# A second block product computed for two pairs at once by the second level of a Strassen-like scheme, half a couple later in the same PSUM banks, and first batches scaled by ScalarE

## The edit

In 13 of the 15 couples (all but the first and the last) product P3 of both pairs is taken out of the pairs and done together, as P2 already is, by seven quarter products R1 to R7 of six matmuls with 256 columns. R1, R6 and R7 run at the end of the odd pair, R2, R5, R3 and R4 in the next couple's even pair, in the banks that Q1 to Q7 used before; their results are added by VectorE to `u4`, kept for both pairs, and the first result halves are finished in the next even pair. The quarter operands need new sums, high halves and low halves (`add_quarters_r`, `high_sums_r`, `high_a22_r`, `low_sums_r`, `low_a22_r`). From the first couple on, the scaling of the first batch of a pair (`scale_even` on VectorE) is done by ScalarE in `scale_y`, and the low half of `h` of every even batch by GpSimd, no longer by VectorE. The order of the instructions of all engines is changed with it. The diff, cut to its core:

```diff
 
 COUPLED = (P1, P7, P6, P5, P3, P4)
+DEEP = (P1, P7, P6, P5, P4)
 Q1, Q2, Q3, Q4, Q5, Q6, Q7 = range(7)
 Q_ORDER = (Q1, Q2, Q6, Q7, Q5, Q4, Q3)
+R1, R2, R3, R4, R5, R6, R7 = range(7)
+R_ORDER = (R1, R6, R7, R2, R5, R3, R4)
+DEEP_COUPLES = range(1, 14)
 QS1, QS2, QS3, QS4, QA22 = range(5)
 QT1, QT2, QT3, QT4 = range(4)
 FIRST_COUPLED = 2
 A12_ODD = 8
+S4_ODD = 9
 ADDS = 5
...
+        def deep(p):
+
+            return p >= FIRST_COUPLED and couple(p) in DEEP_COUPLES
+
         def order_of(p):
 
-            return FIRST if p == 0 else STEADY if p < FIRST_COUPLED else COUPLED
+            return FIRST if p == 0 else STEADY if p < FIRST_COUPLED else DEEP if deep(p) else COUPLED
 
         def kinds_of(p, order):
 
-            return [k for k in order if k != P2 or not odd_of_couple(p)]
+            return [k for k in order if not odd_of_couple(p) or k != P2 and (k != P3 or not deep(p))]
+
+        def p3_of_even(p):
+
+            return (couple(p) + 1) % 2 if couple(p) else 0
+
+        def left_slot(p, k):
+
+            if k != P3 or p < FIRST_COUPLED:
+                return p % 2
+            return 1 - p3_of_even(p) if odd_of_couple(p) else p3_of_even(p)
+
+        def s4_place(p):
+
+            return S4_ODD if odd_of_couple(p) and deep(p) else S4
+
+        def u4_of(p):
+
+            return u4_odd if p % 2 else u4
 
         def a12_place(p):
 
@@ -247,7 +277,7 @@
 
         def place_in_z(p, of):
 
-            return a12_place(p) if of == A12 else of
+            return a12_place(p) if of == A12 else s4_place(p) if of == S4 else of
 
...
             return right[:, :, which // 2 * 2:which // 2 * 2 + 2, B12, ACROSS[which % 2]]
 
+        RIGHT_R = (right_r[0][:], right_r[1][:], right_r_last[:], right[:, :, 0:2, B21, ACROSS[1]])
+
+        def sums_r(part):
+
+            return sums_r_lo[:] if part else left[:, 1, P2].rearrange("p t (w n) -> p (t w) n", n=W4)
+
         NEXT_PLACE = {A11: (0, 0), A12: (0, 1), A21: (1, 0), A22: (1, 1)}
...
@@ -593,7 +650,9 @@
                 pool.affine_select(out=nmask[:, s, node], in_=nmask[:, s, node], compare_op=ALU.not_equal, fill=1.0, base=0,
                                    pattern=[[-1, P]], channel_multiplier=1).then_inc(nmask_ready, 1)
 
-            for b in range(4, FIRST_LOW):
+            for b in (4, *range(5, 6), *range(6, B, 2)):
+                if b >= 5:
+                    pool.wait_ge(y_done, b)
                 low_h(b, b % 2)
...
                     act.wait_ge(z_a11_ready, 1)
                 if k == P2 and p > FIRST_COUPLED:
                     act.wait_ge(q_done, q_count(p - 2, Q2))
+                elif k == P3 and p > FIRST_COUPLED and deep(p - 4 + p % 2 * 2):
+                    act.wait_ge(r_done, r_count(p - 4 + p % 2 * 2, R2))
+                elif k == P3 and p > FIRST_COUPLED:
+                    act.wait_ge(product_done, done_count(max(p - 3 + p % 2, 1), P3))
                 elif p >= 2:
...
+            def high_sums_r(p):
+
+                act.wait_ge(r_quarter_sums_ready, 4 * deep_before(p) + 4)
+                act.wait_ge(r_done, r_count(p, R1) - 1)
+                act.wait_ge(product_done, done_count(1, P2))
+                act.copy(sums_r(0), z_q[:]).then_inc(r_sums_hi_ready, 1)
+
+            def high_a22_r(p):
+
+                act.wait_ge(s_ready, 4 * p + 4)
+                act.wait_ge(r_done, r_count(p, R1) - 1)
+                act.copy(a22_r[:, 0], z[:, S4_ODD, W4:H]).then_inc(r_a22_hi_ready, 1)
 
             def keep_u1(p):
                 act.wait_ge(product_done, done_count(p, P1))
@@ -728,7 +804,9 @@
                 act.wait_ge(product_done, done_count(p, P5))
                 if p:
                     act.wait_ge(c22_summed, p)
-                act.copy(u4[:], bank(BANK_A)).then_inc(u4_ready, 1)
+                if p >= FIRST_COUPLED:
+                    act.wait_ge(r_added, ADDS * deep_before(p))
+                act.copy(u4_of(p)[:], bank(BANK_A)).then_inc(u4_ready, 1)
 
             high_fixed(2)
             high_fixed(3)
...
-            def scale_odd(b):
+            def scale_y(b):
 
                 p = b // 2
                 act.wait_ge(y_done, b + 1)
+                act.wait_ge(s_ready, 4 * p)
                 act.wait_ge(left_lo_ready, left_count(p - 1, P4, LO_ORDER))
                 for c in range(S):
-                    mul = act.activation(z[:, (A21, A22)[c // KS], c % KS * P:c % KS * P + P],
-                                         y_bank(b)[:, c * P:c * P + P], ACT.Copy, scale=dinv_y[:, c:c + 1])
+                    of = ((A11, a12_place(p)), (A21, A22))[b % 2][c // KS]
+                    mul = act.activation(z[:, of, c % KS * P:c % KS * P + P], y_bank(b)[:, c * P:c * P + P],
+                                         ACT.Copy, scale=dinv_y[:, c:c + 1])
                 mul.then_inc(y_ready, 1)
...
+            def deep_even_pair(p):
+
+                keep_u1(p)
+                high_fixed(2 * p + 3)
+                keep_u2(p)
+                scale_y(2 * p + 2)
+                high_a22(p + 1)
+                keep_u4(p)
+                high_left(p + 1, P1)
+                scale_y(2 * p + 3)
+                high_sums(p + 1)
+                high_next(p, (P7, P5, P6))
+                high_fixed(2 * p + 4)
+                high_a22_r(p + 1)
+                high_left(p + 1, P4)
+                high_sums_r(p + 1)
+
+            def deep_odd_pair(p):
+
+                keep_u1(p)
+                high_fixed(2 * p + 3)
+                keep_u2(p)
+                scale_y(2 * p + 2)
+                keep_u4(p)
+                high_fixed(2 * p + 4)
+                high_left(p + 1, P1)
+                scale_y(2 * p + 3)
+                high_next(p, HI_ORDER[1:])
+
+            high_next(0, HI_ORDER[2:])
...
+            def add_quarters_r(p):
+
+                first, second = (z[:, S4, w] for w in ACROSS)
+                other, last = (z[:, S4_ODD, w] for w in ACROSS)
+                n = 4 * deep_before(p)
+                dve.wait_ge(s_ready, 4 * p + 4)
+                dve.wait_ge(sums_lo_ready, couple(p) + 1)
+                dve.tensor_tensor(z_q[:, QS1], other, last, ALU.add).then_inc(r_quarter_sums_ready, 1)
+                dve.tensor_tensor(z_q[:, QS3], first, other, ALU.subtract).then_inc(r_quarter_sums_ready, 1)
+                dve.wait_ge(r_quarter_sums_ready, n + 1)
+                dve.tensor_tensor(z_q[:, QS2], z_q[:, QS1], first, ALU.subtract).then_inc(r_quarter_sums_ready, 1)
+                dve.wait_ge(r_quarter_sums_ready, n + 3)
+                dve.tensor_tensor(z_q[:, QS4], second, z_q[:, QS2], ALU.subtract).then_inc(r_quarter_sums_ready, 1)
+
+            def low_sums_r(p):
+
+                dve.wait_ge(r_sums_hi_ready, deep_before(p) + 1)
+                dve.wait_ge(r_quarter_sums_ready, 4 * deep_before(p) + 4)
+                dve.tensor_tensor(sums_r(1), z_q[:], sums_r(0), ALU.subtract).then_inc(r_sums_lo_ready, 1)
+
+            def low_a22_r(p):
+
+                dve.wait_ge(r_a22_hi_ready, deep_before(p) + 1)
+                dve.wait_ge(s_ready, 4 * p + 4)
+                dve.tensor_tensor(a22_r[:, 1], z[:, S4_ODD, W4:H], a22_r[:, 0], ALU.subtract).then_inc(r_a22_lo_ready, 1)
...
+            def add_r1(p):
+
+                dve.wait_ge(r_done, r_count(p, R1))
+                dve.wait_ge(u4_ready, p)
+                dve.wait_ge(c11_ready, p)
+                dve.tensor_tensor(bank(BANK_B)[:, left_], u4[:, left_], F_BANK[:, left_], ALU.add).then_inc(r_added, 1)
+
+            def add_r6_r7(p):
+
+                dve.wait_ge(r_done, r_count(p, R7))
+                dve.wait_ge(u4_ready, p + 1)
+                dve.wait_ge(c11_ready, p + 1)
+                dve.tensor_tensor(u4_odd[:], u4_odd[:], F_BANK, ALU.add).then_inc(r_added, 1)
+                dve.wait_ge(r_added, ADDS * deep_before(p) + 2)
+                dve.tensor_tensor(BANK_2[:, left_], u4_odd[:, left_], F_BANK[:, right_], ALU.add).then_inc(r_added, 1)
+
+            def add_r5(p):
+
+                dve.wait_ge(r_done, r_count(p, R5))
+                dve.tensor_tensor(bank(BANK_B)[:, right_], u4[:, right_], F_BANK[:, left_],
+                                  ALU.add).then_inc(r_added, 1)
+                dve.tensor_tensor(BANK_2[:, right_], u4_odd[:, right_], F_BANK[:, left_], ALU.add).then_inc(r_added, 1)
 
             def seed_e(p):
 
@@ -1219,6 +1412,12 @@
                 dve.wait_ge(q_done, q_count(p, Q4 if odd_of_couple(p) else Q3))
                 first_free(p)
                 dve.tensor_tensor(half(first_slot(p), 0), c11_bank(p), dinv_row[:, 0:H], ALU.mult).then_inc(c11_ready, 1)
+
+            def scale_c12(p):
+
+                dve.wait_ge(r_done, r_count(p, R4 if odd_of_couple(p) else R3))
+                first_free(p)
+                dve.tensor_tensor(half(first_slot(p), 1), c11_bank(p), dinv_row[:, H:N], ALU.mult).then_inc(c12_ready, 1)
 
...
-            def even_pair(p, more=True):
-
+            def even_pair(p):
+
+                if deep(p - 2):
```

(262 more changed lines are left out.)

41 lines of the change are left out of this document (23 added, 18 removed).

## What the kernel has to compute

```python
h = jnp.maximum(_layernorm(x, axis=-1), 0.0)
# from the batch average of h and the noise: a graph on the 1024 nodes, its 1024 x 1024
# edge weights W, and dinv = deg ** -0.5
Wn = dinv[:, None] * W * dinv[None, :]
xw = jnp.einsum('nbt,to->nbo', xp, weight)        # xp: h with the nodes first
out = jnp.einsum('sd,sbt->dbt', Wn, xw) + bias
return x + jnp.transpose(out, (1, 2, 0))
```

## Baseline

| | before |
|---|---|
| time, median of 3 (lowest to highest) | 829.02 us (828.65 to 829.21) |
| profiled execution: time / span | 829.9 us / 828.1 us |
| mean granted TensorE clock | 0.996 |
| PE busy over the span | 801.5 us (97%) |
| DVE busy over the span | 743.9 us (90%) |
| ACT busy over the span | 529.3 us (64%) |
| POOL busy over the span | 87.6 us (11%) |
| 400 to 500 us: PE / DVE / ACT / POOL busy | 100.00 / 91.96 / 62.34 / 0.00 us |
| 800 to 828 us: PE / DVE / ACT busy | 23.04 / 19.90 / 6.65 us |

### Its profile

How to read it: one execution, slowest core, us unless ns; L and a number is a source line. 1 busy time by engine, 2 the same in 40 slices (tenths; PEclk the granted TensorE clock), 3 DMA queues, 4 the chain that set the end, 5 groups by cost and what they waited for, 6 DMA issues and landing times.

```text
span 828.1 us, 13672 instructions
## 1 busy us (share of the span) xinstructions
PE 801.5 (97%) x5024; PEld 447.9 (54%) x5027; DVE 743.9 (90%) x1186; ACT 529.3 (64%) x865; POOL 87.6 (11%) x175
## 2 busy tenths in 40 slices
PE   2999999989999999999999999999999999999997
PEld 0444474545555555555555555555555555555553
DVE  6999877998998989898989898989898989898986
ACT  3888757986666656565656565656565656565650
POOL 3777571002000000000000000000000000000000
PEclk9999989999999999999999999999999999999999
DMA  8999930022214141414141414141414141414012
GB/s 335 420 420 420 428 161 1 2 77 102 103 52 153 51 153 52 153 53 153 51 153 52 153 52 153 52 153 51 154 51 154 52 153 51 153 52 154 26 77 102
DMA packets 29105, 110.52 MB, mean 133 GB/s; under 512 B 2920, under 2 KB 3056, under 8 KB 28016
## 3 DMA queue, kind: packets, MB, share of 16 engines
q1 hardware_dynamic: 28896, 109.66, 34.9%
q10 hardware_dynamic: 144, 0.00, 0.0%
HBM read 76.09 MB, written 33.56 MB: 132 GB/s over the span
## 4 chain that ended last, share of the span: by engine, by line
PE 91%; ACT 3%; DVE 3%; issue 2%; DMA 1%; POOL 0%; SPq 0%; DVEq 0%; ACTq 0%; POOLq 0%
PE ps L1561 60%; PE ps L1417 10%; PE ps L1594 8%; PE ps L1534 3%; PE ps L1535 3%; PE ps L1536 3%; PE ps L1482 1%; DMA x_most<-in_x_dram 1%; ACT edges_t L756 1%; ACT weights L744 1%; PE ps L1502 1%; ACT adj_t L737 0%; DVE result L1245 0%; DVE adj L975 0%; ACT squares L763 0%
## 5 line engine op out<-in xcount | busy, mean ns | idle before, releaser
L1561 PE MATMUL ps<-right,left 128*128 128x512 f16 x2328 | 518.5, 379 | 2.6 <-ACT u L725 0.7
L1561 PEld LDWEIGHTS ps<-right,left 128*128 128x128 f16 x2328 | 226.6, 98 | 258.3 <-ACT u L725 1.5
L697 ACT CAST left<-z 128x512 f16<-128x512 f32 x202 | 120.1, 617 | 136.2 <-DVE z L1087 67.5
L1130 DVE TENSOR_TENSOR left<-z,left 128x512 f16<-128x512 f32 x202 | 132.0, 685 | 0.9 <-ACT left L697 0.7
L652 ACT ACTIVATE h<-x,norms 128x1024 f32<-128x1024 f32 x62 | 76.8, 1239 | 44.9 <-DVE h_lo L1094 36.7
L1534 PE MATMUL ps<-w_hi,h_hi 128*128 128x128 f16 x496 | 86.3, 219 | 0.0
L1417 PE MATMUL ps<-x_most,ident 128*128 128x512 f32 x166 | 74.9, 613 | 11.7 <-ACT x_most L614 11.7
L1536 PE MATMUL ps<-w_hi,h_lo 128*128 128x128 f16 x496 | 86.3, 219 | 0.0
L1535 PE MATMUL ps<-w_lo,h_hi 128*128 128x128 f16 x496 | 86.3, 219 | 0.0
L1245 DVE SCALAR_TENSOR_TENSOR result<-result,bias_sb,x 128x1024 f32<-128x1024 f32 (+1 forms) x65 | 83.8, 1291 | 0.2
L818 ACT ACTIVATE z<-ps,dinv_y 128x128 f32<-128x128 f32 x240 | 65.1, 382 | 22.7 <-PE ps L1536 22.7
(11 more groups left out here) (179 smaller groups left out, 864.8 us busy)
## 6 DMA issues: line engine op xcount, KB each, us to landing
x<-in_x_dram SPq DMA_DIRECT2D x64, 512.0 KB, 5.2
out_dram<-result SPq DMA_DIRECT2D x63, 512.0 KB, 3.1
x_most<-in_x_dram SPq DMA_DIRECT2D x27, 1024.0 KB, 18.0
x_most<-in_L_gnn_gumbel_dram SPq DMA_DIRECT2D x8, 1024.0 KB, 20.9
x_end<-in_x_dram SPq DMA_DIRECT2D x4, 1024.0 KB, 19.0
x_most<-in_x_dram SPq DMA_DIRECT2D x2, 256.0 KB, 3.0
x_most<-in_x_dram SPq DMA_DIRECT2D x1, 512.0 KB, 6.1
dinv_row<-dinv_dram SPq DMA_DIRECT2D x1, 512.0 KB, 4.6
```

The source lines that it names most:

```text
L697: act.copy(left[:, parity, k, 0], z[:, place_in_z(p, of)]).then_inc(left_hi_ready, 1)
L1130: dve.tensor_tensor(left[:, parity, k, 1], z[:, place_in_z(p, LEFT[k])], left[:, parity, k, 0], ALU.subtract).then_inc(left_lo_ready, 1)
L1561: mm = pe.matmul(bank(BANK[k]), left[:, p % 2, k, left_part, i * P:i * P + P], right[:, right_half, i, RIGHT[k]], start=(k in OPENS and n ...
```

## On the chip

Slower: a run takes 3.2% more time than it did.

The changed kernel takes 854.93 us (median of 4, 852.28 to 859.40) against 829.12 us before: a ratio of 1.0323, 95% interval 1.0308 to 1.0337, so 3.2% slower. The profiled execution took 854.91 us with a span of 853.1 us, 25.0 us longer than before.

A forecast was written before the change was run, and what follows sets the result against it. The prediction took TensorE to bound the changed stage: 829.0 us less 7.7 us of matmul time gives 821.3 us, and about 1.7 us of new waits gives 823.0 us, range 820.8 to 831.0 us.

The forecast's parts named there:

- TensorE's share: In 13 couples, 24 matmuls of 512 columns become 42 of 256: 0.59 us less per couple, 7.7 us in all.
- The narrow handovers: Handovers in the new order leaving under a microsecond: 0.1 to 0.2 us new TensorE wait per couple, about 1.7 us.
- the likeliest case: VectorE stays at about 37.8 us per couple, now out of 40.4 us; time 823.0 us; chance of faster 0.73.
- the collision: GpSimd's low half of h beside VectorE's addition of x, which once took 3.15 us instead of about 1.28 us.
- The rival: GpSimd slows VectorE every couple, to 39.7 of 40.4 us; TensorE stalls about 1 us each; near 834 us; slower: 0.19.

## Review

### Why the prediction was wrong

The prediction said 823.0 us, 0.7% faster, range 820.8 to 831.0 us; measured were 854.93 us, 3.2% slower. The main cause is GpSimd's new work, one low half of `h` per pair: a VectorE operation that reads two operands from SBUF and comes just behind its start is held until it is done, and VectorE's lateness reaches TensorE. With that work cut to 8 of 1,024 columns and nothing else changed (the rest of those low halves is left out) the kernel took 823.09 us, 31.8 us less, and 0.6% less than the 828.79 us that the kernel before took beside it.

Point by point:

- **TensorE's share was right.** Taking 24 matmuls of 512 columns for 42 of 256 columns was priced at 0.59 us less per couple, 40.44 us for 41.03 us. With GpSimd's work small a couple took 40.43 us.
- **The narrow handovers cost nothing by themselves.** The forecast put 0.1 to 0.2 us of new wait on each couple, 1.7 us in all, for additions and copies that come just in time. With GpSimd's work small TensorE had no wait in the steady couples. Only where VectorE was late did they matter: the wait for R1's addition before R6, one that the forecast named, was 2.71, 2.10 and 2.16 us in three couples of the changed kernel. ScalarE, with both scalings now, was busy 74.3% (forecast about 76%), VectorE 91.4% of the time (37.8 of 40.4 us was forecast, which is 94%).
- **The step that failed is the likeliest case's silence on GpSimd.** It counted the 2.4 us per couple taken off VectorE as a plain gain and kept the collision as a rival: every couple struck, VectorE at 39.7 us of 40.4 us, 1 us of wait per couple, 834 us. The trace had a warning in it, an addition of x that took 3.15 us instead of 1.28 us beside the same GpSimd operation. The forecast named it, but put nothing for it into its sum and gave no reason why the two should not meet again. The changed kernel shows it on sums of quarters, on low halves and on additions of x, all operations with two SBUF operands. In the changed kernel a 128x256 sum took 2.35 us for 0.42 us in all 13 couples: 1.93 us of VectorE's time lost, more than the 1.22 us of the low half that GpSimd had taken over in that pair.
- **The rival was also too small.** It had VectorE's loss about right, but not what it costs TensorE: its 1 us per couple was 1.38 us (41.81 us against 40.43 us with GpSimd's work small), and it had no long couples. Between the spans of these two kernels, 853.1 and 820.6 us, lie 32.5 us: 12 x 1.38 = 16.6 us are this loss, 10.5 us the extra of three long couples, 4.5 us the passage into the new order, and 1.0 us had come before. It reached TensorE through ScalarE, which waited for the late sum with the copy of P1 behind it in its queue: TensorE's P6 waited 1.20 us for this copy. With the copy put ahead the kernel took 839.89 us, but a couple still took 41.36 us, as VectorE's lateness then showed at a projection (0.66 us) and before Q5 (0.27 us). The forecast compared VectorE's load with the length of a couple (39.7 of 40.4 us); what counts is how late one operation may be at each handover.
- **What was not seen at all: three couples of 44.1 to 46.1 us**, together 10.5 us over regular ones. The time was 10.9 us less once the loads of x were cut to an eighth (844.02 us). In the longest a store that landed 6 us after its issue made VectorE 1.73 us late, and a late load made GpSimd late by less; GpSimd then came ahead of a 1,024-column low half, which took 3.15 us for 1.22 us, TensorE waited 2.71 us, and its granted clock was 0.50 in the next 2 us, which is the lower of its two levels (1.2 GHz). With GpSimd's work small there were no such couples even with full loads.
- **The passage into the new order had no term.** From the first projection of the last even pair before the first couple with R products to that of this couple's even pair TensorE took 43.60 us even with GpSimd's work small, for 41.02 us before: 2.6 us, almost all of it one wait of 2.40 us for a half result's scaling, which stands there in all five kernels with the change. That the time with GpSimd's work small meets the forecast's 823.0 us is in part luck, as this took the place of the 1.7 us put on the handovers. In the changed kernel the same step took 46.16 us; its granted clock averaged 0.57 over 4 us behind the wait, which by an estimate from these two numbers costs 4 x 0.43 = 1.7 us.

The change without GpSimd is no gain either. With these low halves on VectorE the kernel took 833.78 us, 0.6% slower than before: VectorE was 96% busy, a regular couple took 40.86 us, 0.17 us less than before, and the passage into the new order and one late store took more than that. Most of the 0.59 us per couple that TensorE saves was had only with 2.4 us of VectorE's work per couple gone, and in the orders measured here neither engine did that work for nothing. Whether another place for GpSimd's operation in the order would, no run shows.

### What to carry to other kernels

Before work is moved from VectorE to GpSimd, list what VectorE does in that stretch: an operation with two SBUF operands that comes just behind GpSimd's start is held for the rest of GpSimd's operation (2.35 us for 0.42 us here), one with a PSUM operand is not (two in 1.29 us here), so what counts is where in the order GpSimd's operation falls. One stretched instruction in the trace of the kernel before is a price, to be multiplied by how often the change will bring the two together, and its sum belongs in the likeliest case until a row shows that they do not meet. When a change seems to be too tight, shrink the suspected operation and keep its semaphores: one run told contention from order.

### What the runs showed of the hardware

- The hold goes both ways: GpSimd's low half took 2.30 us where it came first and 2.92 us where VectorE's two-operand operation had started 0.29 us earlier. Recorded starts alone do not settle who is held: in the kernel before, two VectorE low halves with two SBUF operands began just behind and about 0.6 us behind GpSimd's recorded start and were not held, while GpSimd took 3.31 us.
- A wait of 2.71 us of TensorE ended in a stretch of 2 us with a mean granted clock of 0.82, and the next two had 0.50 and 0.83. A wait of 2.10 us in another long couple was also followed by 0.50, one of 2.16 us in the third was not. The waits of 1.20 us in each regular couple left the clock at 1.00. After the same 2.40 us wait ahead of the first couple with R products the clock fell in the changed kernel (0.50 in the 2 us from 254 us) but stayed at 1.00 with GpSimd's work small and with the copy of P1 put ahead; why, no run here settles.
- Of two stores and two loads of 512 KB issued within 2.5 us, the last store landed 5.5 to 6.2 us after its issue in the long couples, and the wait for a load of x was there too; in the regular couple shown it had landed in under 4.4 us. Cutting the loads to an eighth removed all late ones. What makes it late in some couples and not in others, where the four are issued as closely, stays open.
